# A decoder block's attention heads normalised on VectorE between two turns of 32x32 blocks

**Profiler page.** The page is one execution under the profiler, slowest core; times in us unless marked ns, Lnnn a source line. Parts: engine busy times, 40 slices in busy tenths (PEclk is TensorE's granted clock), DMA queues, the critical chain, the costliest instruction groups (busy, mean ns, idle before and its releaser), DMA issues.

```text
span 3873.9 us, 96861 instructions
## 1 busy us (share of the span) xinstructions
PE 3777.4 (98%) x40328; PEld 3061.6 (79%) x40328; DVE 2494.0 (64%) x4784; ACT 1861.3 (48%) x3681; POOL 2488.1 (64%) x3156
## 2 busy tenths in 40 slices
PE   6799999999999999999999999999999999999997
PEld 4577888888888888888888888888888888888875
DVE  5666666666666666666666666666666666666652
ACT  2344554454454454454454455455445445545542
POOL 5766666666666666666666666666666666666631
PEclk8899999999999999999999999999999999999999
DMA  5112111111111111111111121121121111111100
GB/s 165 55 35 69 42 62 56 56 63 50 61 63 45 62 66 45 63 67 42 63 69 42 62 69 42 63 69 42 63 69 42 63 66 45 63 58 53 63 7 9
DMA packets 87089, 221.53 MB, mean 57 GB/s; under 512 B 8263, under 2 KB 53635, under 8 KB 70275
## 3 DMA queue, kind: packets, MB, share of 16 engines
q1 hardware_dynamic: 86658, 215.34, 16.1%
HBM read 164.92 MB, written 50.39 MB: 56 GB/s over the span
## 4 chain that ended last, share of the span: by engine, by line
PE 95%; DVE 2%; ACT 1%; POOL 1%; issue 0%; DMA 0%; SPq 0%; DVEq 0%; POOLq 0%; ACTq 0%
PE ps L804 12%; PE ps L813 11%; PE ps L661 10%; PE ps L681 9%; PE ps L783 9%; PE ps L639 8%; PE ps L746 8%; PE ps L724 7%; PE ps L667 4%; PE ps L619 4%; PE ps L759 3%; PE ps L716 3%; PE ps L773 3%; PE ps L691 2%; PE ps L793 1%; ACT prob L911 1%
## 5 line engine op out<-in xcount | busy, mean ns | idle before, releaser
L1070 POOL TENSOR_TENSOR chunks<-v_windows,xT 128x560 f32<-128x560 f32 (+1 forms) x384 | 872.5, 2298 | 564.0 <-DVE xT L1212 562.5
L1237 DVE TENSOR_REDUCE nmax_pair<-ps 128x16 f32<-128x1920 f32 (+2 forms) x320 | 714.1, 2232 | 258.9 <-PE ps L681 158.3
L911 ACT ACTIVATE prob<-ps 120x1024 f32<-120x1024 f32 (+2 forms) x768 | 630.1, 889 | 239.9 <-PE ps L724 239.8
L1065 POOL TENSOR_TENSOR chunks<-rest,k_windows 128x512 f32<-128x512 f32 (+1 forms) x384 | 552.0, 1452 | 59.4 <-DVE rest L1178 26.1
L804 PE MATMUL ps<-xT,w_up 128*128 128x256 f32 x2048 | 490.7, 388 | 0.0
L813 PE MATMUL ps<-w_down,held 128*128 128x256 f32 x2048 | 453.1, 379 | 3.6 <-DVE held L1283 3.6
L1191 DVE TENSOR_REDUCE held<-chunks 128x80 f32<-128x560 f32 (+1 forms) x384 | 296.0, 771 | 234.9 <-POOL chunks L1070 234.9
L804 PEld LDWEIGHTS ps<-xT,w_up 128*128 128x128 f32 x2048 | 381.5, 191 | 62.8 <-issue 1.8
L813 PEld LDWEIGHTS ps<-w_down,held 128*128 128x128 f32 x2048 | 384.3, 190 | 54.7 <-DVE held L1283 4.9
L1191 DVE TENSOR_REDUCE xT<-chunks 128x32 f32<-128x512 f32 (+1 forms) x384 | 296.6, 773 | 153.7 <-POOL chunks L1065 149.5
L681 PE MATMUL ps<-held 32*128 32x256 f32 (+2 forms) x8192 | 375.3, 314 | 20.4 <-DVE nmax_pair L1237 7.7
(11 more groups left out here) (145 smaller groups left out, 6688.3 us busy)
## 6 DMA issues: line engine op xcount, KB each, us to landing
k_windows<-passed_on SPq DMA_DIRECT2D x64, 1024.0 KB, 4.6
v_windows<-passed_on SPq DMA_DIRECT2D x64, 1024.0 KB, 4.9
x<-in_x SPq DMA_DIRECT2D x64, 256.0 KB, 2.9
passed_on<-rest SPq DMA_DIRECT2D x64, 256.0 KB, 2.0
passed_on<-held SPq DMA_DIRECT2D x64, 256.0 KB, 2.1
out<-x SPq DMA_DIRECT2D x64, 256.0 KB, 2.2
y<-in_ctx SPq DMA_DIRECT2D x64, 120.0 KB, 2.7
w_up<-in_up SPq DMA_DIRECT2D x1, 1024.0 KB, 6.2
```

What stands on the lines that cost most here:

```text
L911: last = nc.scalar.activation(prob_of(seq, L, g)[0:keys, :, col:col + qs], ps[0:keys, first:first + 4, n * qs:(n + 1) * qs], ACT.Exp, scal ...
L1065: last = nc.gpsimd.tensor_tensor(chunk_of(c).rearrange("p (j d) -> p j d", d=D), q_row, window("k", (b + first) * D, (D, n), (1, D)), ALU. ...
L1070: last = nc.gpsimd.tensor_tensor(chunk_of(c).rearrange("p (h i j) -> p h i j", i=HD, j=WINDOW), window("v", b * D + first * HD, (HD, n), ( ...
L1237: nc.vector.tensor_reduce(dst, src, AX_X, ALU.max, negate=True).then_inc(emptied[b], 1)
```

**Timings so far.**

- time, median of 3: 3878.29 us (3878.08 to 3880.84)
- the profiled execution, its time and span: 3875.61 us, 3873.9 us
- TensorE matmul busy: 3777.4 us, 98%
- VectorE busy: 2494.0 us, 64%
- ScalarE busy: 1861.3 us, 48%
- GpSimd busy: 2488.1 us, 64%
- chain that ended last, by engine: PE 95%, DVE 2%, ACT 1%, POOL 1%
- granted TensorE clock, mean of the core: 0.988 of full speed
- PE busy in 0 to 200 us and in 3700 to 3874 us: 106.01 us, 147.24 us

**Reference program.**

```
x = x + local_attn(layernorm(x))            # window of 7 tokens, biases
x = x + cross_attn(layernorm(x), ctx)       # 120 keys, biases
h = layernorm(x)
h = h + causal_attn(rmsnorm(h, n1))         # 256 keys, upper triangle masked
g = rmsnorm(h, n2)
h = h + down(silu(up(g))) * sum(top2(softmax(gate(g))), normalised)
x = x + h
# attn: softmax(q k^T / 4) v per head, heads side by side, then the output projection
```

**Change tried.** For the cross and causal layers one VectorE part `normalise` takes the place of ScalarE's `values` copies, of `untangle` and of `turn_out`. It turns the 32x32 blocks of both PSUM banks in place, takes reciprocals of the sums, multiplies into `o`, and turns the 32x32 blocks of `o` into `xT`, which `project_out` reads. Both single banks are held until the multiplies. The order of heads in the q and k weights, in their biases and in the values matmul changes to suit. `untangle` is gone, and `turn_out` stays for the local layer alone. Costs in the plan, SENIORITY and DELAY are changed, so the orders of all engines are others.

```diff
-DIVIDE, REJOIN = 0.3, 0.2
-SENIORITY = 35.0
-DELAY = {("down", None, "PE"): 65, ("project", 2, "PE"): 40, ("scores", 1, "PE"): -10, ...}
+DIVIDE, REJOIN = 0.33, 0.2
+SENIORITY = 136.0
+DELAY = {("project", 2, "PE"): 270, ("project_out", 1, "PE"): -75, ("up", None, "PE"): 355,
+         ("values", 2, "PE"): 395, ("moments", 0, "DVE"): -225, ("window_times", None, "POOL"): -365, ...}
...
-            a = part("values", (layer,), "PE", ..., [("single", half) for half in halves], ...)
-            drained = []
-            for half in halves:
-                drained.append(part(*half, "ACT", 0.49, [a], (), [("single", half)]))
-            for tb in range(2):
-                attended = through("untangle", (layer, tb), 0.44, "DVE", 0.62, drained, ...)
-        a = through("turn_out", (layer,), 0.44, "ACT", ..., [attended])
-        done = through("project_out", (layer,), 1.73, "DVE", 0.6, [a], also=added)
+            a = part("values", (layer,), "PE", ..., halves, ...)
+            attended = part("normalise", (layer,), "DVE", 2.8, [a], (), halves)
+        if layer == LOCAL:
+            attended = through("turn_out", (), 0.4, "ACT", 0.57, [attended])
+        done = through("project_out", (layer,), 1.63, "DVE", 0.6, [attended], also=added)
...
@@ TensorE
-                                        head = VW * (4 * g + j)
+                                        head = VW * (8 * m + 2 * j + e)
...
-                    elif name == "untangle":
-                        for g in range(4):
-                            last = nc.tensor.transpose(ps[:, b, g * P:(g + 1) * P],
-                                                       acc[s][:, g, tb * P:(tb + 1) * P], ident[:])
...
@@ ScalarE
-                    elif name == "values":
-                        nc.scalar.copy(acc[s][:, 2 * m:2 * m + 2, :]..., ps[:, b, :]).then_inc(emptied[b], 1)
...
@@ VectorE
-                    elif name == "untangle":
-                        v = ps[:, b, :].rearrange("p (h i) -> p h i", i=SLOT)
-                        settle(nc.vector.reciprocal(rsum[s][:, tb, :], v[:, :, HD]))
-                        nc.vector.tensor_tensor(o[s][:, tb, :]..., v[:, :, 0:HD], ..., ALU.mult)...
+                    elif name == "normalise":
+                        L, = args
+                        halves, sums, shares = [], [], []
+                        for m in range(2):
+                            halves.append(bank("values", seq, (L, m)))
+                            in_bank = ps[:, halves[m], :]
+                            nc.vector.transpose(in_bank, in_bank).then_inc(dve_step, 1)
+                            shares.append(in_bank.rearrange("p (e j i) -> p e j i", e=2, i=SLOT))
+                            sums.append(rsum[s][:, m, :].rearrange("p (e j) -> p e j", e=2))
+                        steps[0] += 4
+                        for m in range(2):
+                            dve.wait_ge(dve_step, steps[0] - 3 + m)
+                            nc.vector.reciprocal(sums[m], shares[m][:, :, :, HD]).then_inc(dve_step, 1)
+                        for m in range(2):
+                            dve.wait_ge(dve_step, steps[0] - 1 + m)
+                            nc.vector.tensor_tensor(o[s][:, m, :].rearrange("p (j e i) -> p e j i", e=2, i=HD),
+                                                    shares[m][:, :, :, 0:HD],
+                                                    sums[m].unsqueeze(3).to_broadcast([P, 2, T // 32, HD]),
+                                                    ALU.mult).then_inc(emptied[halves[m]], 1)
+                        for m in range(2):
+                            wait_taken(dve, "values", seq, L, m)
+                            last = nc.vector.transpose(xT[s][:, m, :], o[s][:, m, :])
+                        last.then_inc(attended[s], 1)
```

More of the change, by code:

```diff
@@ L72 @@
 DIVIDED = {"max": "rows", "scores": "rows", "values": "columns"}
-DIVIDE, REJOIN = 0.3, 0.2
-SENIORITY = 35.0
[L77 to L80, removed]
+DIVIDE, REJOIN = 0.33, 0.2
+SENIORITY = 136.0
+DELAY = {("project", 2, "PE"): 270, ("project_out", 1, "PE"): -75, ("project_rows", None, "PE"): -85,
+         ("scores", 2, "PE"): 135, ("turn", 0, "PE"): -25, ("turn_ctx", None, "PE"): 25, ("up", None, "PE"): 355,
+         ("values", 2, "PE"): 395, ("gate", None, "ACT"): -5, ("norm", 1, "ACT"): -50, ("project", 1, "ACT"): 10,
+         ("project", 2, "ACT"): 10, ("turn_ctx", None, "ACT"): 85, ("turn_out", None, "ACT"): -60,
+         ("gate", None, "DVE"): -15, ("max", 2, "DVE"): -5, ("moments", 0, "DVE"): -225,
+         ("moments", 1, "DVE"): 20, ("moments", 3, "DVE"): 5, ("project", 1, "DVE"): 30,
+         ("window_reduce", None, "DVE"): -65, ("moments", 2, "POOL"): -120, ("norm", 0, "POOL"): -15,
+         ("weigh", None, "POOL"): 45, ("window_times", None, "POOL"): -365}
 LOADS = (("local_k", "local_v", "local_bk", "local_bv"), ("local_q", "local_o", "local_bq", "local_bo"),
@@ L145, in sequence_parts @@
         added = [part("norm", (layer,), "POOL", 1.37, [normed])] if layer < CAUSAL else []
-        turned = through("turn", (layer,), 0.44, "ACT", 0.49, [normed])
+        turned = through("turn", (layer,), 0.4, "ACT", 0.49, [normed])
         if layer == LOCAL:
@@ L149, in sequence_parts @@
             for w in "kvq":
-                pe = part("project_rows", (w,), "PE", 1.73, [turned, *before], [("single", ("project_rows", (w,)))])
+                pe = part("project_rows", (w,), "PE", 1.63, [turned, *before], [("single", ("project_rows", (w,)))])
                 before = [pe]
@@ L175, in sequence_parts @@
                 source = through("turn_ctx", (), 0.23, "ACT", 0.27, [loaded])
-            operands = [through("project", (layer, "q"), 1.73, "ACT", 1.84 if layer == CROSS else 1.17, [turned]),
-                        through("project", (layer, "k"), 0.82 if layer == CROSS else 1.73, "ACT", 0.51, [source])]
-            valued = through("project", (layer, "v"), 0.82 if layer == CROSS else 1.73, "DVE",
+            operands = [through("project", (layer, "q"), 1.63, "ACT", 1.84 if layer == CROSS else 1.17, [turned]),
+                        through("project", (layer, "k"), 0.78 if layer == CROSS else 1.63, "ACT", 0.51, [source])]
+            valued = through("project", (layer, "v"), 0.78 if layer == CROSS else 1.63, "DVE",
                              0.33 if layer == CROSS else 0.66, [source])
@@ L181, in sequence_parts @@
             for f, (tb, ms, keys) in enumerate(max_fills(layer, T, C)):
-                pe = 0.85 if layer == CROSS else 1.38 if tb == 0 else 1.12
+                pe = 0.89 if layer == CROSS else 1.44 if tb == 0 else 1.15
                 step = ("max", (layer, f))
@@ L200, in sequence_parts @@
                 ready.append(a)
-            halves = [("values", (layer, m)) for m in range(2)]
-            a = part("values", (layer,), "PE", 1.66 if layer == CROSS else 2.54, [*ready, valued],
-                     [("single", half) for half in halves], [("prob", (layer, g)) for g in range(4)])
-            drained = []
-            for half in halves:
-                drained.append(part(*half, "ACT", 0.49, [a], (), [("single", half)]))
-            attended = None
-            for tb in range(2):
-                attended = through("untangle", (layer, tb), 0.44, "DVE", 0.62, drained,
-                                   also=[attended] if attended else [])
-        a = through("turn_out", (layer,), 0.44, "ACT", 0.57 if layer == LOCAL else 0.49, [attended])
-        done = through("project_out", (layer,), 1.73, "DVE", 0.6, [a], also=added)
+            halves = [("single", ("values", (layer, m))) for m in range(2)]
+            a = part("values", (layer,), "PE", 1.66 if layer == CROSS else 2.54, [*ready, valued], halves,
+                     [("prob", (layer, g)) for g in range(4)])
+            attended = part("normalise", (layer,), "DVE", 2.8, [a], (), halves)
+        if layer == LOCAL:
+            attended = through("turn_out", (), 0.4, "ACT", 0.57, [attended])
+        done = through("project_out", (layer,), 1.63, "DVE", 0.6, [attended], also=added)
     a = part("moments", (3,), "DVE", 0.94, [done])
@@ L216, in sequence_parts @@
     added = part("norm", (3,), "POOL", 1.23, [done])
-    turned = through("turn", (3,), 0.44, "ACT", 0.49, [normed])
+    turned = through("turn", (3,), 0.4, "ACT", 0.49, [normed])
     gated = ("gate", (), "PE")
-    a = through("gate", (), 0.95, "DVE", 0.55, [turned])
+    a = through("gate", (), 0.84, "DVE", 0.55, [turned])
     a = part("gate", (), "ACT", 1.13, [a])
@@ L223, in sequence_parts @@
     for m in range(4):
-        pe = part("up", (m,), "PE", 1.73, [turned] + ([gated] if m > 1 else []), [("single", ("up", (m,)))])
+        pe = part("up", (m,), "PE", 1.63, [turned] + ([gated] if m > 1 else []), [("single", ("up", (m,)))])
         a = part("up", (m,), "ACT", 0.49, [pe] + ups[-2:-1])
         ups.append(part("up", (m,), "DVE", 0.6, [a] + ups[-1:], (), [("single", ("up", (m,)))]))
```

(49 more changed lines are left out.)

**After the run.** Run time went down by 3.8%.

The kernel after takes 3731.35 us (median of 4, 3729.0 to 3731.61), the one before 3878.18 us: the ratio is 0.9618, with a 95% interval of 0.9602 to 0.9635. The profiled execution has a span of 3729.7 us at a granted clock of 0.981, where before had 3873.9 us at 0.988.

The account below looks back on a forecast made before the run. The prediction took TensorE to bound the whole steady part: 3878.3 us before, less 179 us for transposes removed over 64 sequences, plus 6 us given back, made 3705 us, range 3680 to 3752 us.

Parts of the forecast that it names:

- TensorE bounds the steady part, so a transpose taken away is worth the stretch to the next start.: TensorE's stream: four untangle steps at 0.44 us and two turn_out steps at 0.49 us go, 2.8 us a sequence, 179 us.
- A turn of 32x32 blocks costs VectorE about a plain pass.: VectorE's new turns: 692 ns for each 128x512 and 419 ns for each 128x256, together 4.4 us a sequence.
- The rival: VectorE's turns cost three plain passes, some 13 us a sequence; quad-bank reduction late, near 3950 us; slower by over 0.2%: 0.04.
- VectorE goes to 78% and stays off the path.: VectorE in the steady part: busy share rises from about 66% to about 78%, off the path on average, queue answering later.
- The chain from `values` to `project_out` crosses fewer engines, so a lane's latency doesn't grow.: From values to project_out: fewer engine crossings, so no growth in a lane's latency; no size given.
- ScalarE's relief is worth nothing.: ScalarE loses four drains and two copies for each sequence; it limits nothing, so no gain was counted.
- I give back 6 us for all of this.: Allowance of 6 us added for VectorE's later queue, single banks held longer and the new order's ramp at either end.

**Why the prediction was right, and where it missed.**

The prediction was 3705 us with a range of 3680 to 3752 us; 3731.35 us was measured. Direction, cause and range held, and one term of the sum was mis-sized. The kernel became faster because TensorE, which is busy throughout the steady part, has 24 transposes fewer to run for each sequence. The steady part is read by the period, the distance between the starts of two neighbouring `down` steps on TensorE; the drain is what lies behind the 60th of the 64 `down` steps.

- **TensorE bounds the steady part, so a transpose taken away is worth the stretch to the next start.** Right, and it is the main cause. The 24 transposes a sequence that went were put at 2.8 us, from starts in the timeline (0.44 and 0.49 us a block of four); the period fell from 58.42 to 55.63 us, 2.79 us. That close an agreement is partly luck: the two figures were averaged as if both kinds of block were equally many, and with four of the first and two of the second it is 2.74 us, 3 us less over 64 sequences. With 24 transposes put back on TensorE and all else left as after, the period was 58.26 us and the time 3893.96 us, over the 3878 us of before: the whole gain of 147 us was gone. The busy time of the group would have misled: 146.0 us for 256 blocks is 0.57 us a block, because each matmul is counted to its end. The Trainium skill ("TensorE: Matmul & The Clock Gate", Part 4: PE-mode transpose) gives about 275 ns for a 128x128 bf16 transpose in one kernel's context. The trace's record of one in float32 is 273 ns, which agrees as the length of one. An estimate from the page's figure would have been 24 x 275 ns = 6.6 us a sequence, more than twice too much: in the stream one costs 109 ns (twelve in 1.31 us).
- **A turn of 32x32 blocks costs VectorE about a plain pass.** Right: 705 ns for 128x512 in PSUM where the nearest plain pass took 692 ns, and 418 ns for 128x256 where a copy took 419 ns. The Trainium skill ("Vector Engine (DVE) Microarchitecture Reference", section 3.8) says that the reorder array is pipelined to sustain one element per cycle per lane; the trace agrees in so far as a turn takes as long as a plain pass over as many elements. The rival was that a turn costs three times as much, that VectorE's reduction of the group of four banks then comes late in every round, and that the kernel ends near 3950 us. Its price of a turn was wrong. That VectorE's work can bring TensorE to a stop is real: with each bank turned three times, which added 9.3 us a sequence to VectorE's work of before where the rival had 13 us, the kernel took 4114.73 us, and 3973.12 us in another order. But the place was another: from 2000 to 3000 us TensorE waited only at `project_out`, for the result of `normalise` (87.2 us).
- **VectorE goes to 78% and stays off the path.** It went to 75% (3.2 us a sequence and not 4.4: the turns took 4.2 us, and the reciprocals and multiplies that had been there before became cheaper), and TensorE waited for nothing in the stretch from 1000 to 3000 us. But the reason given, a share with room in it, was no reason. What keeps it off the path is the place of the reader in TensorE's fixed order: VectorE's result is ready 1.1 us ahead of its reader in the cross layer and 0.2 us in the causal layer. With the last pair of turns made twice, 0.8 us more of VectorE's work in each layer, at 76% busy, the kernel took 3786.13 us, 54.8 us more; with 3.4 us more in each, at 78% busy, 383 us more.
- **The chain from `values` to `project_out` crosses fewer engines, so a lane's latency doesn't grow.** Right: in the causal layer it was 14.6 us from start to start and is 6.3 us. The gain isn't from this: the run with the transposes put back kept the division on VectorE alone and lost the gain.
- **ScalarE's relief is worth nothing.** Right, by the same run: ScalarE had its relief, and the gain was gone.
- **"I give back 6 us for all of this."** For a longer queue on VectorE, the banks held longer and the two ends together 6 us were put, without a row. This term was mis-sized: it was about 32 us by the medians (64 x 2.79 = 178.6, less 146.8), and 34 us by the spans of the profiled executions (178.6 less 144.2), which can be split. The gain per sequence was counted 64 times, but the ends are no part of the stretch that TensorE bounds. Up to the 4th `down` the gain was 8.0 us where four shares are 11.2 us, and behind the 60th the drain grew from 193.6 to 213.5 us where 11.2 us less was counted; the two are 3 and 31 us. In the drain TensorE is busy 6 us longer, with 62 matmuls more left to do, and idles 14 us more; its mean granted clock is 0.88 where it was 0.94. The new settings aren't the whole reason: with settings near those of before the new path drained in 216.4 us, and the old path under the new settings in 202.5 us. Nor is it the missing transposes, as with them put back it was 219.7 us. Which part of the new path does it was not tried and stays open; of the waits in the drain, that for VectorE's maxima grew from 1.5 to 8.7 us, and that for `normalise` is 2.4 us.

The new settings of the plan are part of the gain, and only together with the new path: with settings near those of before, the changed path took 3786.78 us, with TensorE waiting for ScalarE's exponentials 0.7 us a sequence, and the old path under the new settings took 3946.35 us, more than before.

**What to carry to other kernels.**

Where one engine is busy throughout, price what leaves it by the distance from one start to the next, not by busy time or by the record of one instruction, and check it by the period; count it only for the sequences in the saturated part, and take the fill and the drain on their own. In kernels with a fixed order on each engine, the room of the helping engine is the slack in front of its reader, read from two timelines, and not its idle share. After moving work from one engine to another, order anew: here 55 of 147 us hung on it.

**What the runs showed of the hardware.**

- A wait of TensorE costs more than its idle time: 0.50 us idle ahead of `project_out` lengthened the period by 0.77 us. From the start of the product before to the start of the one that waited it is 2.44 us and was 1.79 us, 0.65 us more; from there to the next step 1.83 us where it was 1.72 us, 0.11 us more. By the records the product before, 1.95 us long, overlaps its successor by 0.16 us where nothing is waited for, and this overlap is what the wait takes besides its idle time.
- Two independent turns of 128x512 on VectorE take 0.62 us each (1.23 us from the first of the pair to the reciprocals, at 1753.58 and 1754.81 us), though one is recorded with 705 ns. Six turns of which each waits for the last take 0.765 us each (4.59 us from the first to the reciprocals, at 2028.00 and 2032.59 us).
- 128x128 float32 transposes back to back on TensorE start 109 ns apart at a granted clock of 1.00 (twelve in 1.31 us), though one is recorded with 273 ns. Beside them stand 8 float32 matmuls of 128x256 in 1.72 to 1.83 us, 215 to 229 ns each.
